# Scatters of token rows: at most two of the 64 in flight

**Trace summary.** The page is one execution under the profiler, slowest core; times in us unless marked ns, Lnnn a source line. Parts: engine busy times, 40 slices in busy tenths (PEclk is TensorE's granted clock), DMA queues, the critical chain, the costliest instruction groups (busy, mean ns, idle before and its releaser), DMA issues.

```text
span 957.4 us, 27862 instructions
## 1 busy us (share of the span) xinstructions
PE 905.5 (95%) x9629; PEld 693.9 (72%) x9630; DVE 470.5 (49%) x1098; ACT 282.0 (29%) x746; POOL 390.5 (41%) x501
## 2 busy tenths in 40 slices
PE   7899999999999999879997699999999999999995
PEld 6667777777777777647775477777777777777774
DVE  3665555555555556455432144444454544445452
ACT  1333333333333333231111123232332323232330
POOL 2233333333333342103767244444444444444442
PEclk9999999999999999779999599999999999999998
DMA  8835544445454532024644022222222222222221
GB/s 282 227 103 149 146 147 150 149 145 147 149 150 151 151 86 78 1 77 150 201 165 138 17 30 36 30 33 30 29 33 30 34 30 34 30 29 33 29 32 23
DMA packets 59468, 88.20 MB, mean 92 GB/s; under 512 B 17826, under 2 KB 38242, under 8 KB 59298
## 3 DMA queue, kind: packets, MB, share of 16 engines
q1 hardware_dynamic: 44434, 71.53, 25.0%
q0 software_dynamic: 13552, 15.09, 11.2%
q10 hardware_dynamic: 1440, 1.03, 0.4%
HBM read 68.35 MB, written 19.28 MB: 92 GB/s over the span
## 4 chain that ended last, share of the span: by engine, by line
PE 84%; POOL 7%; issue 3%; DVE 2%; DMA 2%; ACT 1%; ACTq 1%; DVEq 0%; POOLq 0%
PE ps L1290 21%; PE ps L1278 15%; PE ps L1046 7%; POOL slot_rows L461 6%; PE ps L1273 4%; PE ps L1141 4%; PE ps L1057 4%; PE ps L1099 4%; PE ps L1025 3%; PE ps L1087 3%; PE ps L1115 3%; PE ps L1145 2%; PE ps L1127 2%; PE ps L1262 2%; PE ps L1079 2%
## 5 line engine op out<-in xcount | busy, mean ns | idle before, releaser
L1290 PE MATMUL ps<-arena,stage 128*128 x900 | 208.4, 382 | 0.0
L1290 PEld LDWEIGHTS ps<-arena,stage 128*128 128x128 f32 x900 | 166.6, 192 | 20.0
L472 POOL DMA_INDIRECT out_dram<-stage,token_rows x75 | 117.2, 1563 | 146.4 <-DVE stage L955 143.5
L1278 PE MATMUL ps<-token_rows,token_rows_T 64*128 64x128 f32 x1800 | 164.0, 302 | 0.0
L612 ACT ACTIVATE stage<-ps 128x384 f32<-128x384 f32 x150 | 65.5, 488 | 279.4 <-PE ps L1278 279.4
L1278 PEld LDWEIGHTS ps<-token_rows,token_rows_T 64*128 64x128 f32 x1800 | 120.3, 190 | 15.3
L935 DVE COPY token_rows<-ps 128x128 f32<-128x128 f32 x75 | 21.9, 292 | 182.1 <-PE ps L1263 182.1
L381 POOL TENSOR_TENSOR arena<-arena 128x256 f32<-128x256 f32 x32 | 23.3, 729 | 191.6 <-DVE arena L734 191.6
L1046 PE MATMUL ps<-arena 128*128 128x128 f32 x512 | 74.8, 289 | 5.4 <-ACT arena L519 5.4
L940 DVE TENSOR_TENSOR stage<-ps,stage 128x384 f32<-128x384 f32 x150 | 75.9, 547 | 2.3 <-ACT stage L612 2.3
L1046 PEld LDWEIGHTS ps<-arena 128*128 128x128 f32 x512 | 62.5, 192 | 18.2 <-ACT arena L519 10.1
(11 more groups left out here) (155 smaller groups left out, 1369.3 us busy)
## 6 DMA issues: line engine op xcount, KB each, us to landing
stage<-in_we_dram SPq DMA_DIRECT2D x36, 512.0 KB, 4.3
arena<-in_cond_w_dram SPq DMA_DIRECT2D x64, 256.0 KB, 2.9
arena<-in_we_dram SPq DMA_DIRECT2D x12, 768.0 KB, 4.7
arena<-in_x_both_dram SPq DMA_DIRECT2D x32, 256.0 KB, 2.6
arena<-in_L_cond_bias_dram SPq DMA_DIRECT2D x64, 64.0 KB, 2.7
out_dram<-arena SPq DMA_DIRECT2D x32, 128.0 KB
slot_rows<-be_bc POOLq DMA_DIRECT2D x1, 2700.0 KB, 18.8
token_rows<-slot_rows SPq DMA_DIRECT2D x75, 36.0 KB, 1.8
```

The source lines that it names most:

```text
L472: pool.indirect_dma_start(out_rows, bass.IndirectOffsetOnAxis(s_row[s][:, ID_COL:ID_COL + 1].bitcast(u32), 0), y_sb[t % YR], None, compute ...
L1278: last = mm(ps[:, 2 * g + hf, at], w1x[s % 2][64 * g:64 * g + 64, j * CW + hf * P:j * CW + (hf + 1) * P], s_rowT[s % 2][64 * g:64 * g + 64 ...
L1290: last = mm(ps[:, 4 + s % 2, 0:D], actT_sb[s % 2][:, hf, j * P:(j + 1) * P], arena[:, ds(e * E2 + (NJ * hf + j) * D, D)], start=(hf == 0 a ...
```

**Starting point.**

| | before |
|---|---|
| median of 3 runs | 958.74 us (956.41 to 960.23) |
| profiled execution, its own time | 959.42 us |
| its span in the trace | 957.4 us |
| PE (TensorE matmul) busy | 905.5 us (95%) |
| POOL (GpSimd) busy | 390.5 us (41%) |
| POOL on the chain that ended last | 7%, the scatters of L461 alone 6% |
| L461, the 64 scatters | 62.3 us busy, 973 ns each |
| DMA: bytes moved, mean rate | 88.20 MB, 92 GB/s |

**Computes.**

```
x = x + attn(cond(x))
t = lora(x, language)                           # what the feed-forward part reads
ys = geglu(t @ Ws1 + bs1) @ Ws2 + bs2           # shared expert
w  = softmax over the top 2 of (t @ Wr + br) / TAU
yr = sum over the 2 experts e of a token:  w[e] * (geglu(t @ We1[e] + be1[e]) @ We2[e] + be2[e])
out = x + ys + yr
```

**Change tried.** The semaphore that counts landed scatters becomes two, for even and odd scatters. Ahead of each scatter from the third on, GpSimd waits until the scatter two places ahead has landed. The wait at the end of each half, and that of SyncE before it loads the first rows, now look at both semaphores and ask for the same number of landed scatters as before.

```diff
-        d_w2, d_be2, d_scatter, gate_col = sem("d_w2"), sem("d_be2"), sem("d_scatter"), sem("gate_col")
+        d_w2, d_be2, gate_col = sem("d_w2"), sem("d_be2"), sem("gate_col")
+        d_scatter = [sem(f"d_scatter{h}") for h in range(2)]
@@ SyncE, before the first loads of rows
-            sp.wait_ge(d_scatter, 16 * 2 * NT)
+            for h in range(2):
+                sp.wait_ge(d_scatter[h], 16 * NT)
@@ GpSimd, in the loop over the two choices k
                 for i in range(NT):
+                    sent = (k * NT + i) // 2
+                    if sent > 0:
+                        pool.wait_ge(d_scatter[i % 2], 16 * sent)
                     pool.indirect_dma_start(slot_rows, bass.IndirectOffsetOnAxis(slot[:, k, i:i + 1], 0),
-                                            lrows[:, i, :], None).then_inc(d_scatter, 16)
-                pool.wait_ge(d_scatter, 16 * NT * (k + 1))
+                                            lrows[:, i, :], None).then_inc(d_scatter[i % 2], 16)
+                for h in range(2):
+                    pool.wait_ge(d_scatter[h], 8 * NT * (k + 1))
```

**Predicted.** GpSimd's scatters alone bound the kernel after 520 us: 21 us lost in crowded stretches, about 3 regained between halves, at most +18; less 3 to 4 for backlog, plus 1 for waits, taken as +16: 975 us, range 962 to 995.

**Effect.** New time over old: 1.0231, so slower.

| | before | after |
|---|---|---|
| median | 960.25 us (956.41 to 962.36) | 983.02 us (977.82 to 983.62) |
| ratio, after to before | | 1.0231 (95% interval 1.0213 to 1.0249) |
| span of the profiled execution | 957.4 us | 980.8 us |
| first scatter to copy of the second gate column | 45.37 us | 62.93 us |
| from that copy to the first load of rows | 42.27 us | 46.98 us |

The medians of this table include runs of the kernel before on the same chips as the kernel after. The kernel is 2.3% slower, about 22 us, and the trace places all of it: first scatter to first load of rows takes 109.91 us after (445.44 to 555.35) and 87.64 us before (443.63 to 531.27), 22.3 us more. The rest of the 23.4 us between the spans is a first scatter that starts 1.8 us later and a routed stage that is 0.6 us shorter; the change edits neither stage.

What follows compares the result with a forecast made beforehand.

Steps and rivals of the forecast that it cites:

- the bound: From 520 us to the first row loads: scatters alone set the time, so every microsecond added to them moves the end.
- the discount for a backlog: Crowded scatters of the first half: 5.59 us landing may be partly a backlog of up to 32 scatters; 3 to 4 us off.
- the 1 us added for the waits: All scatters: perhaps 0 to 0.05 us for each extra wait, taken as 1 us added to the forecast.
- how much is crowded: Scatter train: in 37 us of DMA work GpSimd sends 12.5 scatters, not 29; the 16.5 left over take 21 us.
- Its mix of 2.95 and 1.28 us: Scatter train: crowded pace 2.95 us, half of 5.89; quiet pace stays about 1.28 us, GpSimd's issue.
- The clock cost nothing more: TensorE idle before the row loads: clock had already fallen (0.62), so a longer idle stretch costs no further warm-up.

**Why the prediction was right, and which terms were off.**

**What was right: the bound, and where it is paid.** It said that GpSimd's scatters alone set the time after TensorE's shared-expert work ends at 520 us, so every microsecond added to the 64 scatters moves the end. Measured: the train, from the first scatter to the first load of rows, grew by 22.3 us (87.64 to 109.91), the median by 22.8 us (960.25 to 983.02, ratio 1.0231). TensorE's wait for its first row tile grew from 14.04 to 36.49 us.

**The main cause** is late landing beside other DMA traffic, turned into waits by the limit of two. In a quiet stretch the rows of a scatter are written (it lands) 2.2 us after its start, two in flight need (2.2 + 0.3) / 2 = 1.25 us each, and GpSimd's issue needs 1.27 us: the waits were free there, and the pace was 1.27 us after the change as before. Beside the 768 KB weight loads and the 1.5 MB bias load scatters landed late, in up to 6.7 us, and GpSimd stood still: waits above the usual 0.30 us added 21.0 us among the first 32 scatters and 4.5 us among the other 32, and the wait between these halves shrank by 3.3 us. With the loads of weights cut to a sixth the limit cost 11.3 us (968.03 against 956.70 us without it), with four in flight only 0.27% (963.00 us, ratio 1.0027), with one in flight about 90 us (1050.56 us in one run), most of it because one at a time takes 2.45 us for each scatter even in the quiet. The unlimited kernel had late landings too (5.59 us for the last scatter of the first half); it went on issuing over them and waited for one once, in 4.67 us between the halves.

**The step that failed: the discount for a backlog.** The prediction read the 5.59 us landing of the 32nd scatter before the change as perhaps in part the queue of scatters ahead of it, took 3 to 4 us off, and so came to +16 us. With one scatter in flight, where no queue can build, landings beside the loads still took 4.07 and 6.44 us. And with small weight loads and no limit, where a queue could build, the 32nd scatter landed in at most 2.6 us. The landing was the traffic's, and the discount should not have been made. It and the next term both made the forecast too low; against them stands only the 1 us added for the waits.

**The term that was too small: how much is crowded.** It took 37 us of DMA work (a DMA share of 0.66 over 46 us and of 0.70 over 10 us) in which a scatter takes 2.95 us, half of 5.59 + 0.30, and came to a loss of 21 us. The waits came to 25.5 us: 19.2 up to 494 us, where its sum has 17; 4.3 beside the bias load, where it has 4; and 1.9 elsewhere, where it has nothing. Its mix of 2.95 and 1.28 us in the 46 us is a scatter per 2.04 us on average, and the first 48.7 us after had one per 2.12 (23 scatters from 445.44 to 494.12), so the pace was nearly right. It counted the stretch before the bias load, in which output is stored, as quiet:

```profile
489.00:510.00 21.00, 21.00 (x137) 15.29 (x135) 6.88 (x15) 3.25 (x6) 15.84 (x18) 1.00 0.22 72
```

In that stretch after the change 1.8 us of the 1.9 fell, in one wait, and one 16 KB packet of the instruction queue moved just ahead of it. With weights, bias and stores all small, 3.4 us of waits stood beside the three such packets of the train. The stores have a part too: with weights and bias small, cutting each store to an eighth shortened the train by 2.7 us (92.71 to 89.99, one trace each; the intervals of the medians overlap). How the rest of the 19.2 us divides between loads, stores and packets no run shows.

**Waits have no price of their own.** The prediction added 1 us for the extra waits. In the quiet end the interval between starts is 1.27 us, as before the change, and with four in flight 57 of the 60 waits left the idle time at 0.30 us.

**The clock cost nothing more**, as forecast: the granted clock was 0.51 (the lower level, 1.2 GHz) in the 32 us in which TensorE was idle. Before the change it had already fallen in the shorter idle stretch (a mean of 0.62 over 9 us), and both kernels start the routed experts at 0.50. From the first transposing matmul of a row tile to the end took 423.0 us after and 423.9 us before.

**The skill beside it.** The Trainium skill, DMA: Bandwidth & Descriptors, section "Anatomy of one DMA — SWDGE (gpsimd) path", gives about 2.0 us plus bytes over 436 GB/s for one DMA of this path and puts most of it down to the write receipt; for 128 rows of 288 bytes that is an estimate of 2.1 us, and the traces agree in the quiet (2.15 us with one in flight). Beside other traffic they do not: up to 6.7 us. The same page, section "Queues, rings and completion order", says that each DMA engine takes turns between the queues that have work, a whole packet at a time; landings that grow beside weight loads with a single scatter in flight agree with it, though no run here tells this sharing from other ways in which loads can delay a write.

**What to carry to other kernels.**

A limit of n on transfers in flight costs nothing as long as (landing + dispatch) / n stays below the issue pace, and the landing to put in is the one beside the traffic of that stretch: here 2.2 us in the quiet and up to 6.7 us beside loads, so that two cost 22 us. Four cover a landing of 4 x 1.27 - 0.30 = 4.8 us, and cost 2 to 3 us. A quiet tail of the trace says little of it; read the landing where the DMA share is high, and look at stretches with a small share as well. And when the limited engine is off the critical path at the time of the waits, look whether it is on it later: here the waits fell under TensorE's work and were all paid after it.

**What the runs showed of the hardware that was not expected.**

- A scatter of 128 rows of 288 bytes, alone in flight, took 2.15 us to land in the quiet, 4.07 us beside one 768 KB load and two 128 KB stores, and 6.44 us beside three such loads and the stores behind them. Traffic made it late with no other scatter in flight.
- Three single 16 KB packets of the instruction queue, each about 1 us on one of 16 DMA engines, stood beside waits of 0.99 to 1.35 us above the usual 0.30 when at most two scatters were in flight. The link is inferred.
- Waiting on a semaphore that has been reached adds nothing that can be seen (57 of 60 waits with four in flight) to the 0.30 us between two indirect DMAs of GpSimd.
